# A fused attention, state-space and feed-forward kernel: convolution kernel in small pieces, angles in PSUM, and other orders of evictions, stores and key loads

### Which function is being tuned?

```python
# x: (32, 32, 512). Attention: 32 query heads, 8 key heads, D = 128
q, k, v = x @ Wq.T, x @ Wk.T, x @ Wv.T            # split into heads
q, k = rope(rmsnorm(q), pos), rope(rmsnorm(k), pos)   # pos = seqlens + 0..31
k_all = concat([k_cache[block_table], k])         # 16 pages of 32 keys, and 32 new ones
v_all = concat([v_cache[block_table], v])
o = softmax(mask(q @ k_all.T * SCALE)) @ v_all
a = o.reshape(b, s, HQ * D) @ Wo.T
# a convolution along the last axis (512), its kernel K from a state-space model
denom = g[:, None] - Lambda[None, :]              # 512 roots x 64 states, complex
cauchy = lambda v: (v[None, :] / denom).sum(-1)
at_roots = c * (k00 - k01 * (1 / (1 + k11)) * k10)    # k.. = cauchy of four products
K = ifft(at_roots).real
x = x + causal_conv(a, K) + D * a
# then a linear layer with LoRA per sequence (z), and eight gated rank-16 experts:
# q, k = z @ Wq.T, z @ Wk.T; w = softmax over experts of (q . k) / sqrt(32)
x = x + z @ W.T + b + sum_e w_e * ((z @ A_e.T) @ B_e.T)
```

### What does the change do?

Four things change. The convolution kernel's steps are cut into some twenty pieces, one behind each head from head 1 to head 22, with intermediate tiles in PSUM banks 4 to 6; the DFT table is loaded after the small vectors and a weight block and has a semaphore of its own; the transform moves from head 27 to head 23, the copy of its result to head 29, and its store from GpSimd to SyncE. The angles of the rotary tables lie in PSUM banks 2 and 3, are worked out ahead of the fourth low part of x, and TensorE waits for the sines before it writes those banks; two stores of new values move behind the sines and two behind the first squares. At the first sequence of a half, evictions of q stand ahead of stores of new values, two softmax steps ahead of the last store, and VectorE does the first reciprocal a step later. Eight of the second sequence's key pages are issued before the first sequence's value pages, and one output weight block is issued after all keys and values.

```diff
-        tmp4 = scratch(256)
+        tmp4 = bank(5)[:, 256:512]
+        dpart = bank(4).rearrange("p (r c n) -> p r c n", r=2, c=4)
-        den = scratch(256).rearrange("p (c n) -> p c n", c=4)
+        den = bank(5)[:, 0:256].rearrange("p (c n) -> p c n", c=4)
-        inv = scratch(512).rearrange("p (r c n) -> p r c n", r=2, c=4)
-        big1 = big1_.rearrange("p (v c n) -> p v c n", v=4, c=4)
+        inv = bank(6).rearrange("p (r c n) -> p r c n", r=2, c=4)
+        big1 = PS[:, 2048:3072].rearrange("p (v c n) -> p v c n", v=4, c=4)
...
-        ang = part(12288, 512)
+        ang = bank(2)
-        angc = part(13824, 512)
+        angc = bank(3)
...
                 pages = page_registers(0)
-                load_keys(0, 0, pages)
+                load_key_pages(0, pages, 0, NPP)
+                load_new_keys(0, 0)
                 load_w(h, 12)
                 load_w(h, 13)
+                sp.wait_ge(proj_ready, h * PROJ + 11 * TILES)
+                sp.sem_inc(sp_past, 1)
+                pages = page_registers(1)
+                load_key_pages(1, pages, 0, 8)
+                pages = page_registers(0)
                 for j in range(NPP):
...
                 pages = page_registers(1)
-                load_keys(1, 1, pages)
+                load_key_pages(1, pages, 8, NPP)
+                load_new_keys(1, 1)
...
                     load_value_page(1, j, pages[j])
-                load_w(h, 15)
                 with sp.Fori(1, HB // 2) as bb:
                     for par in range(2):
                         load_kv(bb * 2 + par, par)
 
+                load_w(h, 15)
                 sp.wait_ge(o_done, QUADS * (h + 1))
                 sp.sem_inc(sp_past, 1)
-                load_w(h, 14)
                 with sp.If(h < 1):
...
-                                     (svec[:, 9, :], bass.AP(rows_d.tensor, 7 * NSTATE, [[0, P], [1, NSTATE]])),
-                                     (dft.rearrange("p r c n -> p (r c n)"), dft_d)]:
+                                     (svec[:, 9, :], bass.AP(rows_d.tensor, 7 * NSTATE, [[0, P], [1, NSTATE]]))]:
                         sp.dma_start(dst, src).then_inc(space_in, 16)
+                load_w(h, 14)
+                with sp.If(h < 1):
+                    sp.dma_start(dft.rearrange("p r c n -> p (r c n)"), dft_d).then_inc(dft_in, 16)
...
                 for n in range(16, BLOCKS):
+                    if n == 20:
+                        with sp.If(h < 1):
+                            sp.wait_ge(krow_ready, 3)
+                            sp.dma_start(kp_d.rearrange("(a n) -> a n", a=1), krow).then_inc(kp_out, 16)
                     load_w(h, n)
...
-                with pool.If(h < 1):
-                    pool.wait_ge(krow_ready, 3)
-                    pool.dma_start(kp_d.rearrange("(a n) -> a n", a=1), krow).then_inc(kp_out, 16)
...
-                for m in range(TILES):
-                    store_v(0, m)
                 with act.If(h < 1):
                     act.wait_ge(misc_in, 16 * NMISC)
...
+                for m in range(2, TILES):
+                    store_v(0, m)
                 for n in range(KU):
                     upper(2 + n // TILES, n % TILES)
                     squares(n)
+                    if n < 2:
+                        store_v(0, n)
...
                 for m in range(2):
-                    store_v(1, m)
                     for n in range(2):
                         keep_q(KU + 4 * TILES - LAG + 2 * m + n, 1)
+                    store_v(1, m)
...
-                store_v(1, 2)
                 for n in range(2):
                     keep_q(KU + 4 * TILES - 2 + n, 1)
+                store_v(1, 2)
                 act.wait_ge(turn_read, NQK * (h + 1))
                 step(0, 0, 0, True)
+                step(0, 0, 1, True)
                 store_v(1, 3)
                 act.wait_ge(row_ready, 16 * (h + 1))
                 act.sem_inc(act_past, 1)
-                for g in range(1, HK):
+                for g in range(2, HK):
                     step(0, 0, g, True)
...
-                with pe.If(h < 1):
-                    pe.wait_ge(misc_in, 16 * NMISC)
+                pe.wait_ge(trig_ready, 2)
                 whole_block(1)
...
-                    if head == HQ - 5:
+                    if head == 23:
                         with pe.If(h < 1):
                             transform()
...
-            lower_x(0)
+            lower_x(0, range(3))
+            prologue()
+            lower_x(0, range(3, KC))
             with dve.Fori(0, HALVES) as h:
-                with dve.If(h < 1):
-                    prologue()
-                    dve.wait_ge(trig_ready, 2)
+                dve.wait_ge(trig_ready, 2)
...
-                    if g < HK:
+                    if first and g == 1:
+                        dve.wait_ge(exp_done, s)
+                        V.reciprocal(rinv[:, 0:1], rsum[:, 0:1]).then_inc(rinv_ready, 1)
+                    if g < HK and not (first and g == 0):
...
                         lower(head)
-                        if head == 2:
-                            dve.wait_ge(space_in, 16 * 6)
+                        if head == 1:
+                            dve.wait_ge(space_in, 16 * 5)
                             steps()
+                        elif head == 2:
+                            denominators_re()
+                        elif head == 3:
+                            denominators_im()
+                        elif head == 4:
+                            moduli()
                         elif head == 5:
-                            denominators()
+                            inverses()
+                        elif head == 6:
+                            inverse_parts()
+                        elif head == 8:
+                            numerators_re()
...
+                        elif head == 10:
+                            products(0)
                         elif head == 11:
-                            numerators()
+                            cross_products(1)
...
+                        elif head == 22:
                             at_roots()
                             dve.sem_inc(roots_ready, 1)
+                        elif head == 29:
+                            dve.wait_ge(kern_ready, 1)
+                            V.memset(krow[:, 0:HID], 0.0).then_inc(krow_ready, 1)
```

More of the change, by code:

```diff
@@ L266, in build @@
         v4 = vv_.rearrange("p (r a b n) -> p r a b n", r=2, a=2, b=2)
-        tmp4 = scratch(256)
+        tmp4 = bank(5)[:, 256:512]
+        dpart = bank(4).rearrange("p (r c n) -> p r c n", r=2, c=4)
         dd = scratch(512).rearrange("p (r c n) -> p r c n", r=2, c=4)
-        den = scratch(256).rearrange("p (c n) -> p c n", c=4)
+        den = bank(5)[:, 0:256].rearrange("p (c n) -> p c n", c=4)
         dt2 = scratch(256).rearrange("p (c n) -> p c n", c=4)
-        inv = scratch(512).rearrange("p (r c n) -> p r c n", r=2, c=4)
-        big1_ = scratch(1024)
-        big1 = big1_.rearrange("p (v c n) -> p v c n", v=4, c=4)
-        big2 = scratch(1024).rearrange("p (v c n) -> p v c n", v=4, c=4)
+        inv = bank(6).rearrange("p (r c n) -> p r c n", r=2, c=4)
+        big1 = PS[:, 2048:3072].rearrange("p (v c n) -> p v c n", v=4, c=4)
+        big2_ = scratch(1024)
+        big2 = big2_.rearrange("p (v c n) -> p v c n", v=4, c=4)
         S = scratch(32).rearrange("p (r v c) -> p r v c", r=2, v=4)
@@ L278, in build @@
         assert max(free[0], 2 * (KSZ + VSZ) + GU * P) <= KVSZ
-        krow = big1_[0:1, :]
+        krow = big2_[0:1, :]
         pos = part(12032, 8)
-        ang = part(12288, 512)
+        ang = bank(2)
         angn = part(12800, 512)
         angs = part(13312, 512)
-        angc = part(13824, 512)
+        angc = bank(3)
         misc_in = sem("misc_in")
@@ L290, in build @@
         space_in = sem("space_in")
+        dft_in = sem("dft_in")
         x_in = [sem(f"x_in{c}") for c in range(KC)]
@@ L458, in page_registers, with load_key_pages @@
                     return pages
-                def load_keys(b, par, pages):
-                    for j in range(NPP):
+                def load_key_pages(par, pages, first, last):
+                    for j in range(first, last):
                         sp.dma_start(kbuf(par)[:, j, :, :].rearrange("p g t -> p (g t)"),
@@ L464, in load_keys, with load_new_keys @@
                             .then_inc(k_in[par], 16)
+                def load_new_keys(b, par):
                     sp.dma_start(kbuf(par)[:, NPP, :, :].rearrange("p (u g) t -> p u (g t)", u=UNITS),
@@ L481, in load_kv @@
                     sp.wait_ge(k_free, h * HB + b - 1)
-                    load_keys(b, par, pages)
+                    load_key_pages(par, pages, 0, NPP)
+                    load_new_keys(b, par)
                     sp.wait_ge(v_free, h * (HB - 1) + b - 1)
@@ L686, in store_v @@
                         .then_inc(v_read, 1)
-                    act.wait_ge(v_read, h * (2 * TILES) + col * TILES + m + 1)
```

(104 more changed lines are left out.)

### What does the profiler show before the change?

The page is one execution under the profiler, slowest core; times in us unless marked ns, Lnnn a source line. Parts: engine busy times, 40 slices in busy tenths (PEclk is TensorE's granted clock), DMA queues, the critical chain, the costliest instruction groups (busy, mean ns, idle before and its releaser), DMA issues.

```text
span 1304.4 us, 28634 instructions
## 1 busy us (share of the span) xinstructions
PE 1246.8 (96%) x7378; PEld 1040.6 (80%) x7378; DVE 812.0 (62%) x1725; ACT 809.2 (62%) x2258; POOL 759.2 (58%) x885
## 2 busy tenths in 40 slices
PE   7899988999999998998999999889999999999998
PEld 6678877889999895764777788778989999878856
DVE  5976655776767766862328766556767767655422
ACT  5566766788878874332326766667878878743320
POOL 4344457788888874533214434568888888744330
PEclk9999999999999998998999999999999999999999
DMA  7244379999999935304243432798999999433300
GB/s 246 97 130 130 98 198 250 225 237 236 236 227 232 239 78 180 137 1 146 81 142 115 134 124 98 199 247 212 234 243 225 232 233 232 106 110 134 97 33 33
DMA packets 148008, 214.82 MB, mean 165 GB/s; under 512 B 24980, under 2 KB 119510, under 8 KB 142166
## 3 DMA queue, kind: packets, MB, share of 16 engines
q1 hardware_dynamic: 130566, 204.86, 58.6%
q10 hardware_dynamic: 17328, 9.04, 2.4%
q0 software_dynamic: 32, 0.00, 0.0%
HBM read 203.33 MB, written 10.49 MB: 164 GB/s over the span
## 4 chain that ended last, share of the span: by engine, by line
PE 77%; DVE 6%; SPq 5%; issue 4%; DMA 4%; ACT 2%; ACTq 1%; POOL 0%; DVEq 0%; POOLq 0%
PE PS L1088 15%; PE PS L1056 8%; PE PS L956 4%; PE PS L950 4%; PE PS L952 4%; PE PS L1098 4%; PE PS L1153 3%; PE PS L1150 3%; PE PS L1144 3%; PE PS L1195 2%; SPq L475 2%; PE PS L936 2%; SPq L462 2%; PE PS L1021 2%; PE PS L1023 2%
## 5 line engine op out<-in xcount | busy, mean ns | idle before, releaser
L605 POOL TENSOR_TENSOR kv_parts<-kv,k_hi 128x544 fp32r<-128x544 f32 x192 | 258.7, 1348 | 56.8 <-ACT k_hi L781 53.2
L1088 PE MATMUL PS<-probT,kv 128*128 128x128 f32 x2048 | 272.7, 277 | 6.9 <-DMA kv<-in_vpages 6.9
L1088 PEld LDWEIGHTS PS<-probT,kv 128*128 128x128 f32 x2048 | 250.6, 193 | 7.9 <-DMA kv<-in_vpages 6.0
L565 POOL TENSOR_TENSOR ring_parts<-ring,kv_parts 128x512 fp32r<-128x512 f32 x96 | 128.1, 1338 | 217.7 <-ACT kv_parts L671 187.8
L1559 DVE COPY probT<-PS 128x512 f32<-128x512 f32 x256 | 175.5, 686 | 3.1 <-PE PS L1056 3.1
L822 ACT ACTIVATE ring<-ring,smin 128x544 f32<-128x544 f32 x192 | 143.8, 749 | 45.6 <-DVE smin L1553 41.7
L1553 DVE CUSTOM_DVE_ANT_0 ring<-PS,mask,rq 128x544 f32<-128x544 f32 x192 | 149.8, 780 | 22.2 <-PE PS L1044 13.9
L781 ACT ACTIVATE k_hi<-kv 128x544 fp32r<-128x544 f32 x192 | 125.9, 656 | 60.4 <-PE PS L1044 52.3
L627 POOL TENSOR_TENSOR ring_parts<-ring,kv_parts 128x512 fp32r<-128x512 f32 x64 | 89.2, 1398 | 104.2 <-ACT kv_parts L876 104.2
L593 POOL TENSOR_SCALAR ring<-ring,rinv 128x512 f32<-128x512 f32 x192 | 135.3, 704 | 0.0
L1056 PE MATMUL PS<-consts,ring 128*128 128x128 f32 x768 | 117.7, 276 | 6.8 <-DVE probT L1559 5.9
(11 more groups left out here) (223 smaller groups left out, 2855.2 us busy)
## 6 DMA issues: line engine op xcount, KB each, us to landing
kv<-in_kpages SPq DMA_DIRECT2D x512, 128.0 KB, 2.8
kv<-in_vpages SPq DMA_DIRECT2D x512, 128.0 KB
ring<-in_w SPq DMA_DIRECT2D x44, 1024.0 KB, 4.9
v_new<-kv ACTq DMA_DIRECT2D x16, 256.0 KB, 4.8
k_new<-kv ACTq DMA_DIRECT2D x16, 256.0 KB, 2.4
kv<-k_new SPq DMA_DIRECT2D x32, 128.0 KB, 2.6
kv<-v_new SPq DMA_DIRECT2D x32, 128.0 KB
kv<-in_xT SPq DMA_DIRECT2D x8, 256.0 KB, 5.6
```

The costliest lines, as they stand in the source:

```text
L565: nc.gpsimd.tensor_tensor(slot_lo(n % SLOTS)[:, c, :], slot(n % SLOTS)[:, c, :], block_hi[:, (n % 2) * KC + c, :], ALU.subtract)\
L605: nc.gpsimd.tensor_tensor(kbuf_lo(par)[:, :, g, :], kbuf(par)[:, :, g, :], k_hi[:, e % 2, :].rearrange("p (j t) -> p j t", t=PSIZE), ALU.s ...
L1088: mm = nc.tensor.matmul(PS[:, at:at + D], vbuf(bpar)[:, c, gg * D:(gg + 1) * D], probT[:, g % 2, c * P:(c + 1) * P], start=(c == 0 and a = ...
```

### How fast was the old version?

| | |
|---|---|
| median of 3 runs | 1304.55 us |
| profiled execution | 1306.34 us |
| its span | 1304.4 us |
| granted TensorE clock, mean | 0.988 |
| TensorE busy | 1246.8 us (96%) |
| VectorE busy | 812.0 us (62%) |
| ScalarE busy | 809.2 us (62%) |
| GpSimd busy | 759.2 us (58%) |
| DMA, mean over the span | 165 GB/s |

### What was expected?

The prediction took TensorE, busy for 96% of the span, to bound the kernel, with its waits to be won. 8 + 8 + 4 = 20 us off 1304.5 gave 1284 us, range 1274 to 1295.

### Faster or slower?

Change in run time: -2.6%.

The changed kernel takes 1272.2 us (median of 4 runs, 1269.22 to 1274.1) against 1305.7 us beside it (4 runs): a ratio of 0.9742, 95% interval 0.9716 to 0.9768, or 33.7 us less.

What follows compares the result with a forecast made beforehand.

Steps and rivals of the forecast that it cites:

- the output projection of the first half: First half's output projection: TensorE's waits for low parts, the Toeplitz matrix and between heads mostly go, 8 us less.
- the first sequences of the two attention stages: First batches of attention: earlier key pages, moved weight block, earlier softmax steps take 4 us per half, 8 us.
- the start and the first blocks of the second half: Earlier angles and rotation tables at the start give 3 us, the store order in the second half 1 us.
- two stretches of 10 us: First batches of attention: TensorE idle 2.38 us in one stretch and 2.45 us in another; 4 us taken per half.
- the fourth low part of x, now behind the angles: Start: costs TensorE more than the tables give back; part of the 1310 us case; slower by over 0.3% had chance 0.03.

### Why the prediction fell short

**The direction and the places were right.** The prediction took 20 us off, from three places: 8 us from the output projection of the first half, 8 us from the first sequences of the two attention stages, and 4 us from the start and the first blocks of the second half. All three became shorter. The measured time is 33.7 us less (1272.2 us, ratio 0.9742, interval 0.9716 to 0.9768), below the range of 1274 to 1295 us.

**The step that failed: only TensorE's waits were summed, and its busy time was taken as fixed.** That sum was 20 us. TensorE's idle time fell from 57.6 to 36.6 us, by 21.0 us. What the sum left out is the busy time, which fell from 1246.8 to 1234.1 us with the same 7378 instructions: 12.7 us. Before, the granted clock stood at 1.2 GHz for about 31 us of the span, mostly in and after TensorE's waits; in the changed kernel for about 3 us. The profile of the kernel before showed it (a granted clock of 0.88 from 172 to 182 us), and it was not priced. These are the two profiled executions; the granted clocks of the other runs (0.996 and 0.997 after, medians of 0.990 and 0.989 before) make it about 9 us, an estimate, and the waits some 25 us. That the idle sum came within 1 us is in part luck: the attention stages lost 10.4 us of idle time where 8 us were forecast, the start and the first blocks of the second half 3.1 us where 4 us were.

**The convolution kernel's part is the largest, 14.5 us where 8 were predicted.** With it alone in the kernel before, the time was 1291.23 us (ratio 0.9889, 0.9867 to 0.9912). That kernel's TensorE was idle for 8.2 us less and busy for 6.6 us less. The whole change made that stage 13.5 us shorter, 7.5 us of idle time, near the 8 predicted, and 6.0 us of faster matrix work, which was not counted. The Toeplitz product alone, which ran right after the wait of 4.48 us, went from 11.41 to 8.86 us.

**Was the clock a cost of its own?** Partly. With eight throwaway products in place of two waits (three ahead of a low part, five ahead of the Toeplitz matrix), or four at the matrix alone, the Toeplitz product took 8.8 to 8.9 us in place of 11.41 us, so a wait and the low clock behind it do hang together. The kernel did not become measurably faster by that: 0.9996 (0.9983 to 1.0009) with eight, 0.9985 (0.9966 to 1.0004) with four, which leaves room for the 2 us that four could have given. In both profiles time had been lost before the product, at head 6, which waits for VectorE behind fourteen steps for the denominators (508.4 to 518.1 us with four). TensorE waited 3.49 and 4.06 us there, where it waited 0.74 us before, and the clock was low behind that wait: single products took 0.63 us in place of 0.40 us for 3 us. So a full clock at heads 3 to 5 could win nothing, since head 6 began no earlier for it. With the convolution part alone, all waits for VectorE in that stage were gone, and idle and busy time both fell. How much of the 12.7 us the clock would give without the shorter waits stays open. Within the kernel before, runs with a granted clock 0.001 higher were about 1 us shorter (19 runs on one chip, 18 on another), a correlation only.

**The attention stages gave 15.4 us where 8 were predicted, and the loads are the larger cause.** With the two load moves alone the kernel took 1292.36 us (0.9904, 0.9888 to 0.9921), 12.5 us less; with the new order of evictions and softmax steps alone 1302.19 us (0.998, 0.9968 to 0.9993), 2.6 us less. The prediction took 4 us a half from two stretches of 10 us. The idle time that went was 5.2 us in each half, since the waits ran on into later stretches: from 205 to 225 us TensorE was busy for 17.9 of 20 us before, and for 20 us with the loads moved. Shorter matrix work added 1.8 and 3.2 us. Eight key pages alone gave 7.7 us (0.9941, 0.9919 to 0.9963), so the weight block's 1 MB is worth about 4.8 us, a rough difference of two intervals that overlap.

**The start gave 3.5 us, where 4 were predicted.** This was not run alone; it is read from the traces. The start and the first blocks of the first half became 1.6 us shorter and the first blocks of the second half 1.9 us (3 and 1 predicted). The prediction feared that the fourth low part of x, now behind the angles, would hold TensorE up, and it does: TensorE waits 3.24 us for it. In exchange the wait of 3.11 us behind the rotation tables is gone. In the second half a wait of TensorE for VectorE fell from 1.46 to 0.29 us; it stayed at 1.5 us with the convolution part, the loads or the softmax order alone, so by elimination it belongs to the order of the stores.

The three largest steps of the angles took 5.07 us in SBUF and 2.15 us with one input in PSUM. The tables took 4.94 us before and 2.76 us after, and their operands are in SBUF both times. GpSimd, which reads SBUF, worked beside all of the 5.07 us and from 30.77 us on beside the 4.94 us; it was idle for 1.8 of the 2.15 us and all of the 2.76 us. So the tables gained by running at another time, and for the angles' three steps the timing and PSUM are not told apart.

The Trainium skill, page "SBUF — State Buffer", section "Who interferes with whom", says that a VectorE instruction with two inputs in SBUF contends with a GpSimd instruction that reads SBUF. The 4.94 and 2.76 us of the same instructions agree with it, and the 5.07 us too.

The page "TensorE: Matmul & The Clock Gate" of the Trainium skill, section "HAM oscillation — how this bites in real kernels", says that waits between groups of products throttle the array, so that the next group starts at the lower rate. The trace agrees at the Toeplitz product (11.41 us behind the wait of 4.48 us, 8.8 to 8.9 us with the wait filled). It was not so behind each wait: the same wait of 2.1 us at the first head was followed by the low clock in the kernel before, and by the full clock in the changed kernel and with eight throwaway products, all of which stand later.

The four parts, 14.5, 12.5, 2.6 and 3.5 us, add up to 33.1 of 33.7 us. The first three have intervals of 1.6 to 3 us to each side and the last was not run alone, so a large interaction is unlikely and a small one is not excluded.

### What carries over to other kernels?

When TensorE bounds a kernel, price a removed wait twice: once as idle time, and once as the matrix work that follows it at a lower granted clock, read from the clock beside each stretch and from the duration of the same instruction elsewhere. Then look for the next wait behind it, here a long run of steps on VectorE between two heads, since time that is given back only counts if nothing else takes it. Loads that nobody needs soon should not stand between those that everybody waits for: in each half, 1 MB moved out of a crowded stretch and 1 MB of keys issued earlier were worth 12.5 us together. When one execution is compared with one other, look at where the low stretches of the clock fell and at the clocks of the unprofiled runs, since both change without the code.

### What did the runs show that was not expected?

Idle TensorE time has a cost beyond itself: in the profiled pair 12.7 us of 33.7 us came from the same instructions running at the higher clock. And filling waits with throwaway products, at 7.1 us of added work, left the kernel at the same time (1304.98 us against 1305.45 us) and not at a worse one.

VectorE's plain scalar steps (one input) on 128x512 values are slower in PSUM than alone in SBUF, and faster than in SBUF beside GpSimd. The timelines of the angles and of GpSimd, before and after:

```profile
17.10 6.54 POOL L565 TENSOR_TENSOR ring_parts<-ring,kv_parts 128x512 fp32r<-128x512 f32 x4 [1.38 <-ACT kv_parts L671]
...
17.43 5.07 DVE L1311 SCALAR_TENSOR_TENSOR qo<-qo 128x512 f32<-128x512 f32 x3
22.54 1.39 DVE L1312 TENSOR_SCALAR qo<-qo 128x512 f32<-128x512 f32 x1
23.96 0.43 DVE L1313 TENSOR_SCALAR qo<-qo 128x512 f32<-128x512 f32 x1
...
30.77 2.92 POOL L565 TENSOR_TENSOR ring_parts<-ring,kv_parts 128x512 fp32r<-128x512 f32 x2 [7.12 <-ACT kv_parts L671]
```

```profile
15.03 2.15 DVE L1329 SCALAR_TENSOR_TENSOR PS<-qo,PS 128x512 f32<-128x512 f32 x3
...
16.79 4.98 POOL L582 TENSOR_TENSOR ring_parts<-ring,kv_parts 128x512 fp32r<-128x512 f32 x4 [2.08 <-ACT kv_parts L685]
17.22 0.69 DVE L1330 TENSOR_SCALAR qo<-PS 128x512 f32<-128x512 f32 x1
17.94 0.70 DVE L1331 TENSOR_SCALAR PS<-PS 128x512 f32<-128x512 f32 x1
...
22.24 2.76 DVE L1487 SCALAR_TENSOR_TENSOR kv<-trig,normw 128x256 f32<-128x256 f32 x8
```

The step that clips the angle took 1.39 us in SBUF with GpSimd at work and 0.69 us out of PSUM with GpSimd at work. The step behind it took 0.43 us in SBUF with GpSimd idle and 0.70 us in PSUM with GpSimd at work. The same step in PSUM with GpSimd idle is not among the runs; two plain copies out of PSUM with GpSimd idle, at 599.32 us of the kernel before, took 1.39 us, 0.70 us each. So the move pays where GpSimd works beside it, and by the copies costs a little where it does not.
